# A router's matmuls over two blocks of tokens at a time, in every second step of a pipelined attention

## The diff under test

The eight blocks of 64 tokens become four pairs of 128 tokens, each of eight matmuls with 128 moving columns. The pairs run in steps 7, 9 and 11 and after the steps, at the places where blocks 1, 3, 5 and 7 ran; steps 6, 8, 10 and 12 have no router work. The semaphore that the copy of the logits waits for now counts four pairs.

```diff
-            act.wait_ge(ru["log_pe"], CHUNKS)
+            act.wait_ge(ru["log_pe"], CHUNKS // 2)
...
-            def router_up(k):
-
-                if k == 0:
+            def router_up(p):
+
+                if p == 0:
                     pe.wait_ge(router_in, 16 * 4)
-                pe.wait_ge(m_lnT, k + 1)
+                pe.wait_ge(m_lnT, 2 * p + 2)
                 tok = lnT_all.rearrange("p (n r) -> p n r", r=8)
-                half, at = k // 4, 256 + k % 4 * 64
+                half, at = p // 2, 256 + p % 2 * 128
                 for r in range(8):
-                    ins = pe.matmul(banks[64 * half:64 * half + 64, 5, at:at + 64], wu[:, r * 64:(r + 1) * 64],
-                                    tok[:, k * 64:(k + 1) * 64, r], start=(r == 0), stop=(r == 7))
+                    ins = pe.matmul(banks[64 * half:64 * half + 64, 5, at:at + 128], wu[:, r * 64:(r + 1) * 64],
+                                    tok[:, p * 128:(p + 1) * 128, r], start=(r == 0), stop=(r == 7))
                 ins.then_inc(ru["log_pe"], 1)
...
-                k = j - 6
-                if L == 0 and here(k):
-                    router_up(k)
+                k = j - 7
+                if L == 0 and here(k) and k % 2 == 0:
+                    router_up(k // 2)
...
-            router_up(7)
+            router_up(3)
             pe.wait_ge(ru["log"], 1)
```

## What the kernel has to compute

```python
x = x + tanh(g_xattn[0]) * L0_xattn_ref(layernorm(x), ctx_1024, ctx_1024, ...)
...
x_flat = x.reshape(-1, D1 * D2)            # 512 tokens x 1024
logits = x_flat @ W_router.T               # 512 x 64
vals, idx = top_k(logits, 2)
probs = softmax(vals, axis=-1)
...                                        # the experts idx work on the token
```

## Baseline

| | |
|---|---|
| time, median of 3 runs | 455.57 us (453.21 to 456.04) |
| profiled execution, its own time | 455.78 us |
| its span in the profile | 454.0 us |
| mean granted TensorE clock | 0.955 |
| TensorE matmul busy | 379.6 us (84%) |
| VectorE busy | 309.8 us (68%) |
| ScalarE busy | 254.8 us (56%) |
| chain that ended last, by engine | PE 65%, DVE 19%, issue 9% |
| router matmuls (L1173), busy and share of the chain | 16.6 us; 5.4% of the chain within the first 150 us is theirs |
| router blocks on that chain, start | 48.88, 57.03, 63.94 and 85.45 us |
| end of the first attention's steps, start of the expert weight gather | about 85 us, 95.7 us |

### Profiler output for the unedited kernel

One profiled execution on the slowest core, in us unless ns is written; L12 is line 12 of the kernel. 1 busy time (PEld: TensorE's weight loads), 2 busy tenths in 40 slices (PEclk: granted clock), 3 DMA queues, 4 the chain that ended last, 5 costly groups with the idle time before them and its releaser, 6 DMA issues.

```text
span 454.0 us, 18953 instructions
## 1 busy us (share of the span) xinstructions
PE 379.6 (84%) x8234; PEld 302.5 (67%) x8234; DVE 309.8 (68%) x944; ACT 254.8 (56%) x466; POOL 160.4 (35%) x241
## 2 busy tenths in 40 slices
PE   0997898889988877897787877769988599999996
PEld 0765666779978877565676766657665365777654
DVE  2579999666677777645544556646895888888853
ACT  2496733256677876783342433366885466765541
POOL 7228574700044442310010111333445065444444
PEclk9799999779999999998998999989998689999999
DMA  7970211000022332003000000004100000000001
GB/s 207 210 195 7 48 25 25 1 1 4 6 61 76 98 96 62 3 10 86 3 5 5 4 4 4 4 3 126 38 1 1 1 3 23 25 23 25 24 28 44
DMA packets 22611, 18.35 MB, mean 40 GB/s; under 512 B 2080, under 2 KB 18848, under 8 KB 22528
## 3 DMA queue, kind: packets, MB, share of 16 engines
q1 hardware_dynamic: 22528, 17.14, 14.0%
HBM read 13.47 MB, written 2.10 MB: 34 GB/s over the span
## 4 chain that ended last, share of the span: by engine, by line
PE 65%; DVE 19%; issue 9%; ACT 4%; DMA 2%; SPq 1%; POOL 0%; DVEq 0%; ACTq 0%; POOLq 0%
PE banks L1352 6%; PE banks L1537 5%; PE banks L1518 5%; PE banks L1462 5%; PE banks L1370 5%; PE banks L1432 5%; PE banks L1484 4%; PE banks L1383 4%; PE banks L1334 3%; PE banks L1335 3%; PE banks L1163 3%; DVE region_a L1012 3%; PE banks L1267 2%; PE banks L1274 2%; DVE x_res L861 2%
## 5 line engine op out<-in xcount | busy, mean ns | idle before, releaser
L537 ACT ACTIVATE region_a<-banks 128x1024 f32<-128x1024 f32 (+2 forms) x49 | 38.7, 806 | 30.2 <-PE banks L1432 19.1
L511 POOL TENSOR_TENSOR region_a<-region_h 128x512 f32<-128x512 f32 x32 | 39.7, 1271 | 40.9 <-DVE region_h L1121 40.9
L537 ACT ACTIVATE region_h<-banks 128x512 f32<-128x512 f32 (+2 forms) x40 | 30.4, 775 | 33.5 <-PE banks L1163 16.4
L491 POOL COPY region_r<-region_x 32x256 f32<-32x256 f32 x64 | 25.3, 395 | 66.0 <-PE banks L1352 63.0
L520 POOL TENSOR_TENSOR x_res<-x_res,w_att 128x128 f32<-128x128 f32 x32 | 14.0, 459 | 89.3 <-DVE w_att L1033 89.3
L1025 DVE COPY region_t<-banks 64x1024 f32<-64x1024 f32 x16 | 19.6, 1228 | 37.2 <-PE banks L1484 35.9
L1432 PE MATMUL banks<-shared,region_r 128*64 128x128 bf16 x1024 | 34.6, 224 | 5.7 <-issue 3.1
L537 ACT ACTIVATE region_t<-banks 64x1024 f32<-64x1024 f32 x16 | 16.3, 1018 | 40.1 <-PE banks L1484 37.1
L1352 PE MATMUL banks<-region_h,region_r 64*64 64x64 f32 x1024 | 37.5, 217 | 0.9 <-issue 0.9
L1370 PE MATMUL banks<-region_r,region_a 64*64 64x64 f32 x1024 | 29.0, 225 | 10.2 <-issue 10.2
L1432 PEld LDWEIGHTS banks<-shared,region_r 128*64 128x64 bf16 x1024 | 30.5, 112 | 9.0 <-issue 4.3
(11 more groups left out here) (212 smaller groups left out, 917.0 us busy)
## 6 DMA issues: line engine op xcount, KB each, us to landing
x_res<-in_x SPq DMA_DIRECT2D x8, 256.0 KB, 8.7
region_h<-in_ctx SPq DMA_DIRECT2D x8, 256.0 KB, 4.8
region_a<-in_w_down_router SPq DMA_DIRECT2D x16, 128.0 KB, 2.9
region_t<-in_ctx SPq DMA_DIRECT2D x8, 256.0 KB, 3.9
out_x<-x_res SPq DMA_DIRECT2D x8, 256.0 KB, 2.3
region_t<-region_h SPq DMA_DIRECT2D x12, 128.0 KB, 2.4
region_t<-in_a_down SPq DMA_DIRECT2D x8, 128.0 KB, 2.8
region_t<-in_b_down SPq DMA_DIRECT2D x8, 128.0 KB, 2.9
```

The lines of the kernel that those rows point to most:

```text
L491: pool.tensor_copy(dst, src).then_inc(xbd_pool, 1)
L511: pool.tensor_tensor(h_s(k)[:, part], h1_s[:, part], h2_s[:, part], ALU.add).then_inc(ff["h"], 1)
L537: return act.activation(dst, src, ACT.Copy)
```

## Measured

Slower: a run takes 2.5% more time than it did.

The changed kernel takes 467.02 us (median of 4 runs, 463.19 to 471.37); the kernel before 455.81 us (453.21 to 459.07). The ratio is 1.0247, with a 95% interval of 1.0195 to 1.03: slower, and outside the range that was given; whether by more than 2% the interval leaves open. The run of 471.37 us was disturbed and is left out of the ratio. The profiled execution of the changed kernel took 466.01 us, with a span of 464.2 us against 454.0, so the two traces differ by 10.2 us.

The account below looks back on a forecast made before the run. It took the chain of waits to run on TensorE from 48 to 70 us, then VectorE, ending in the last router block. Tail +1.6 and early steps -0.9 summed to +0.7 us: 456.3 us, range 453.6 to 458.8 us.

Parts of the forecast that it names:

- The size of a pair: Router matmuls on TensorE: strided columns stream at half rate, so a pair takes 3.7 us where two blocks took 4.0.
- The tail: Last router block, nothing beside it: 2.09 us becomes a last pair of 3.7 us, +1.6 us before the logits are copied.
- The early steps: Earlier router blocks on the chain: three (6.0 us) become one pair (3.7 us), at most -2.3 us, counted as -0.9 us.
- The step that failed: Whole kernel: the sum of +0.7 us held only router terms, the tail and the early steps, none for later stages.
- The rival: Router pairs: weight load is the cost, a pair takes 2.9 us, tail +0.8, early steps -3.1: 453.3 us; no separate chance.

Follow-up runs that it names:

- Repeats of the changed kernel: Changed kernel with 128 or 256 no-operation instructions ahead of TensorE's first step, which never took effect in the traces: 465.57 us with 128, 466.78 us with 256.
- three traces of the kernel before: Kernel before as it was, and with 128 or 256 no-operation instructions ahead of TensorE's first step: 455.81, 455.52 and 456.79 us.
- the eight traces: Kernel before and changed kernel, each plain, with 128 or 256 no-operation instructions, and with 64 added matmuls: 455.81, 455.52, 456.79, 464.43; 467.02, 465.57, 466.78, 458.68 us.

## Review

### Why the prediction was wrong

The prediction was 456.3 us, with a range of 453.6 to 458.8 us; the kernel took 467.02 us. The main cause of the measured loss is where the blocks of 256 instructions of TensorE's code now end: in the down gather and experts, TensorE runs out of instructions more often and stands still until the next block is there (seven pauses of 9.2 us in all on one line of matmuls, where the kernel before had three of 3.9 us). With 64 tiny matmuls added in an early wait, results unused, which put the 128 missing instructions back and left the pairs as they are, the changed kernel took 458.68 us, 8.3 us less. With the same 64 matmuls added to the kernel before, which has no pairs, it took 464.43 us instead of 455.59. Repeats of the changed kernel took 465.57 and 466.78 us. So 7 to 8 of the 11 us are the position of the code, and about 3 us are left for the pairs.

- **The size of a pair.** Claim: the router's moving columns, eight elements apart, stream at half rate, so a pair takes 3.7 us against 4.0 for two blocks. It took 3.83 us, and 3.97 us as the last one. One record grew from 298 to 413 ns, 115 ns for 64 more columns; by adjacent columns (297 ns for 128 against 240 ns for 64, 57 ns) it would have been some 355 ns. This step held in kind. In its sum, 107 ns for 64 of these columns and 18 ns fixed, the split stands in no row; the pair puts it at 114 ns (3.83 less 2.01 us, over 16 records) and 12 ns. That the step of eight is the reason was not tested by a run with adjacent columns. The Trainium skill, "SBUF — State Buffer", section on the DMA port swizzle, says that reads of SBUF run at full bandwidth only with at least two hits in each 16-byte line, so that float32 may step by four elements; here the step is eight, and the trace agrees in that the columns cost about double.
- **The tail.** Claim: +1.6 us before the logits are copied, since nothing runs beside the last block. It grew from 2.09 to 3.97 us, +1.9 us. Right in kind, slightly too small.
- **The early steps.** Claim: they give back 0.9 us. They gave back nothing: the last router work starts at 85.44 us with pairs and at 85.45 us without. Only one early pair is on the changed kernel's chain (55.39 us), and from 64 to 84 us that chain runs on VectorE, but for 3 us of issue and GpSimd. The term was mis-sized; this and the tail make +1.9 us at the first gather matmul, where the sum had +0.7.
- **The step that failed: the sum stopped at the router.** The prediction took everything behind the logits, 358 us of the kernel, as unchanged, because its instructions are, and named nothing by which it could grow. It took 366.6 us in the changed kernel. The down gather and experts alone grew from 98.8 to 104.8 us at equal busy time and nearly the same granted clock (0.97 against 0.96), mainly through pauses of 1.0 to 1.5 us on one line, 9.2 us in all in place of 3.9, each of which ends 1.2 to 1.6 us after a packet of 16 KB of instructions lands. The chain of the kernel before already had 9% of "issue" in it, 40 us that depend on no named wait; the prediction did not ask what this time was.
- **The rival and the chances.** The rival named went to a faster kernel through cheaper pairs, 453.3 us, and the chance of slower by over 1% was put at 0.06, with no mechanism behind it. Had the code stayed where it was, the pairs alone would have given about 458.7 us, just inside the range of 453.6 to 458.8; the forecast of 456.3 us would have been 2.4 us short even so.

What is left open: why TensorE goes on only 1.2 to 1.6 us after a packet has landed, and what sets the moment at which a packet starts. Of the pairs' own 3 us (458.68 against 455.59, the 64 added matmuls included), 1.1 us stand ahead of the gather in the profiled execution (96.8 against 95.7 us), 1.0 us in the gather and 1.8 us in the first expert stage (64.3 against 62.5 us), where pauses put down to issue came to 12.4 us in place of 10.2. The gather took 28.5 to 29.7 us in three traces of the kernel before, whose work is the same, so its part is not settled.

### What to carry to other kernels

Fewer instructions are not free of consequence in a long unrolled stream: a change of the instruction count ahead of a tight loop shifts every later code boundary, and a loop of which a few turns come near a whole number of blocks (here two turns and three) keeps meeting them in the same places. When a profile shows "issue" on the chain, count the records between the pauses, and look at when the instruction packets land. Before judging a change that adds or removes instructions, put the count back in an idle stretch with instructions that the trace shows, and time both; otherwise a 3 us change reads as an 11 us one, and an improvement of 2% may be nothing but another position of the code.

### What the runs showed of the hardware

- In the down gather and experts, TensorE pauses of up to 1.7 us fall on a fixed grid of 127.2 matmul records, about 256 instructions with the weight loads; a shift of the stream by 128 instructions was worth +8.8 us in one kernel and -8.3 us in the other.
- What a boundary costs depends on where it falls: mostly 0.8 to 1.6 us late in a block of 64 matmuls of L1484, 0.5 us or nothing in the block of L1462 ahead of it, in the kernels before and after.
- All 145 pauses of over 0.6 us that the eight traces put down to issue end 1.20 to 1.62 us after a 16,384-byte instruction packet lands, and 2.2 to 2.9 us after it starts; the packet starts 18 to 84 matmul records ahead of the pause.
- 128 or 256 no-operation instructions on TensorE neither moved the pauses nor changed the time (455.52 and 456.79 us against 455.81 in the kernel before).
- 64 matmuls of 2 moving columns on 32 stationary ones took 1.87 us, 29 ns each.
